# Embedding, selective scan and a mixture-of-experts feed-forward: expert gate weights streamed per tile, B in PSUM, a gating product on GpSimd, router scores token by token

## The chip, the core and the metric

The kernel runs on one core of one Trainium2 chip. The metric is device time in microseconds (us) of one execution; the profile is of one further execution of the same kernel. The engines are TensorE (PE, with its weight loads listed apart as PEld), VectorE (DVE), ScalarE (ACT), GpSimd (POOL) and SyncE (SP), which here only issues DMAs.

## The reference, cut to what matters

Four sequences, each of 37 image tokens and 512 text tokens of width 256, pass one selective-scan layer (state size 16) and one mixture-of-experts layer (8 experts, the best 2 per token, 2 shared experts, hidden width 512). All in float32.

```python
# scan layer, per token t, channel d, state n
A_bar = exp(delta[t, d] * A[d, n])
h     = A_bar * h + (delta[t, d] * x[t, d]) * B[t, n]
y     = sum_n h * C[t, n] + D[d] * x[t, d]          # then residual, layer norm
# feed-forward
ffn(x, w1, w2, w3) = silu(x @ w1.T) * (x @ w3.T) @ w2.T
out = x + sum over the 2 shared experts of ffn(...) + sum over the 2 chosen experts of gate * ffn(...)
scores = x @ router_w.T + expert_bias               # the 2 largest of 8 choose the experts
```

## The kernel before, in words

**Stages.** After a start of some 40 us the kernel scans five segments: segment 0 holds the image tokens of all four sequences (148 columns), segments 1 to 4 the text tokens of one sequence each (512 columns). Then follows a transition, in which tokens are sorted by expert, and a routed stage of 39 tiles of 128 sorted rows, each tile belonging to one expert.

**A scan step.** A segment has 2 halves of the channels (h), 4 groups of states (q) and 4 channel blocks (j); one (h, q) is a unit. A text segment has 8 units of 4 steps, 32 steps. A step handles 128 partitions x 512 columns: ACT writes the decay exp(delta*A) into PSUM (L980, two buffers), DVE forms the product (delta*x)*B into a ring of 10 SBUF buffers (`product`, L1185) and scans over it (L1201), POOL multiplies the states by C (L624), and PE sums a finished unit over the states (`scan_sums`, L735). B and C go through DRAM: ACT copies them to `bcT`, a DMA stores them to `bc_rows`, four DMAs load them back, repeated over the partitions, into `bc` (`load_bc`, L497); `repeated` holds delta and delta*x, repeated in the same way.

**What sets the order.** Every engine visits the same numbered places: place n is step n, and the tables BEFORE, PLANS and AFTER put the other work of neighbouring segments at places (a pair like `"up": (15, 30)` spreads its items over places 15 to 29 of each segment). At place n DVE runs scan n-1 and product n+1, ACT decay n, POOL the multiplication n-2, PE the sum of the unit that ended at n-3. Each engine's queue is strictly in order, so an item that waits holds up all that stands behind it. The items of the segment before that matter here: `x2trans` (transposed normed tokens to `x2T`), `scores` and `logits` (router: a product of 8 rows x 512, a bias on ACT, transposes back), `up` (PE: two products `up1` and `up3` per hidden block j, 8 blocks, L860; ACT: tanh of half of up1, L1106), `gate` (DVE: `tanh_h` = (tanh+1)*up1, L1322, then `gated` = that times up3, L1329) and, in the segment after, `down` (PE, L870). In segment 0's and 1's time there is also `embed` work for later sequences.

**PSUM.** Eight banks: 2 for decays, 2 for the sums y (`p_y`, by half), 4 for all else, handed round in the order of the items (`fill`, `BANKS = 4`). PE waits for a bank until its last reader has released it.

**Transition.** After the last scan DVE chooses experts and computes slots, POOL scatters the rows to DRAM (`sorted_x`, 36 indirect DMAs, L658), PE and DVE do the last segment's `up`, `gate` and `down`, DVE builds the tables of tiles (`find_rows`, end at L1446, semaphore `experts_ready`), and SP loads all weights of all experts into SBUF (`w1r`, `w3r`, `w2r`: 24 DMAs of 512 KB).

**A routed tile** (`tile(j)` of each engine). PE: `up(j)`, where the tokens `xgT` are stationary and the weights stream as the moving operand, 512 columns each (L901), into 2 banks each for w1 and w3; `xtrans(j+1)`; `down(j-1)` (L920); `gtrans(j)`, four transposes of `rgate` (L910). ACT: silu (L1134), the scaled output `ry` (L1120). DVE: `rgate` (L1455), copy of its transpose to `rgT` (L1459). POOL: a cast, `fetch_tile(j+2)` (gather, L688) and `put(j-1)` (an accumulating scatter to `out`, L606), which waits until the put before has landed (`y_out`).

## Time and profile before

| | us |
|---|---|
| median of 3 runs | 732.78 (732.74 to 735.11) |
| the profiled execution, its own time | 733.6 |
| its span from first to last instruction | 731.8 |
| PE busy | 584.1 (80%) |
| DVE busy | 461.3 (63%) |
| POOL busy | 412.3 (56%) |
| ACT busy | 251.8 (34%) |

The profiled execution took 0.8 us more than the median, and 1.8 us of it lie outside its span. A busy share is a mean over stages with different limits, so the rows below are read by stage. Times of rows are us from the start of the span; an operation printed as `MATMUL ... x4` counts hardware records, of which a float32 matmul has two and a transpose one. The end of a matmul is modelled, so its pace is read from the starts of records that follow each other, not from their durations.

### The profile page before, as it was taken

The page shows a single profiled execution, that of the slowest core. Times are in us where ns is not written, and L with a number is a line of the kernel's source. Part 1 is how long each engine was busy: PE and PEld are TensorE (multiplying, and loading weights), DVE is VectorE, ACT ScalarE, POOL GpSimd, SP SyncE. Part 2 cuts the span into 40 slices and gives each one's busy share as a digit, 9 for nine tenths or more (in the row PEclk, how much of TensorE's full clock was granted, in tenths as well). Part 3 has the DMA queues.
Part 4 walks back from the last instruction along what each step waited for, and adds up shares of the span by engine and source line. Part 5 has one row for each costly group of instructions (what it writes and reads, how often), then busy time and mean ns, then how long its engine had stood idle before and what let it go on. Part 6 is the DMA issues. An engine that isn't in the chain of part 4 may idle for free.

```text
span 731.8 us, 8525 instructions
## 1 busy us (share of the span) xinstructions
PE 584.1 (80%) x2194; PEld 324.6 (44%) x2194; DVE 461.3 (63%) x842; ACT 251.8 (34%) x521; POOL 412.3 (56%) x355
## 2 busy tenths in 40 slices
PE   3851665785599976969499699859999999999992
PEld 2520422542144632327133464536666666666661
DVE  4348688999999999999989855703322332332220
ACT  0356446444644357333433121012222222222220
POOL 3117768667856558567766457714455544444542
PEclk9975658897899997998699899979999999999997
DMA  6035773416061241605300049922222333222222
GB/s 158 0 102 102 208 238 53 102 59 144 14 116 57 74 108 15 133 29 146 86 1 0 0 153 396 375 89 44 45 43 44 47 50 51 44 45 44 44 45 31
DMA packets 35263, 64.66 MB, mean 88 GB/s; under 512 B 6549, under 2 KB 21525, under 8 KB 34831
## 3 DMA queue, kind: packets, MB, share of 16 engines
q1 hardware_dynamic: 22844, 47.26, 24.4%
q0 software_dynamic: 10592, 15.86, 11.4%
q10 hardware_dynamic: 1778, 0.96, 0.6%
q8 instruction: 22, 0.36, 0.2%
q14 instruction: 27, 0.21, 0.1%
HBM read 35.65 MB, written 12.47 MB: 66 GB/s over the span
## 4 chain that ended last, share of the span: by engine, by line
PE 51%; DVE 19%; issue 13%; POOL 7%; ACT 4%; DMA 3%; DVEq 1%; SPq 1%; POOLq 0%; ACTq 0%
PE psum L901 18%; PE psum L920 9%; PE psum L860 7%; DVE ring L1185 6%; DVE ring L1201 5%; POOL sorted_x L658 5%; PE psum L870 3%; PE psum L735 3%; PE psum L910 2%; PE psum L800 2%; DVE gated L1329 1%; DVE tanh_h L1322 1%; DVE stat L1228 1%; PE psum L891 1%; PE psum L838 1%
## 5 line engine op out<-in xcount | busy, mean ns | idle before, releaser
L624 POOL TENSOR_TENSOR ring<-ring,bc 128x512 f32<-128x512 f32 (+1 forms) x144 | 210.9, 1473 | 91.5 <-DVE ring L1201 77.0
L1201 DVE TENSOR_TENSOR_SCAN ring<-psum,after_image,ring 128x512 f32<-128x512 f32 x128 | 163.3, 1277 | 11.6 <-DVE gated L1329 6.9
L980 ACT ACTIVATE psum<-repeated,a_neg 128x512 f32<-128x512 f32 (+1 forms) x160 | 98.5, 626 | 80.7 <-DVE ring L1201 80.6
L606 POOL DMA_INDIRECT out<-ry,aim x39 | 62.0, 1590 | 111.9 <-ACT ry L1120 96.0
L1185 DVE TENSOR_TENSOR ring<-repeated,bc 128x512 f32<-128x512 f32 x128 | 99.7, 779 | 5.0 <-issue 5.0
L1455 DVE TENSOR_TENSOR rgate<-rsilu,psum 128x512 f32<-128x512 f32 x39 | 26.8, 688 | 93.6 <-PE psum L901 93.6
L735 PE MATMUL psum<-ring,red 128*32 128x512 f32 (+1 forms) x320 | 53.2, 707 | 38.1 <-POOL ring L624 38.0
L920 PE MATMUL psum<-w2r,rgT 128*128 x312 | 73.9, 380 | 1.5 <-DVE rgT L1459 1.5
L901 PE MATMUL psum<-w1r,xgT 128*128 x156 | 73.7, 595 | 0.2
L901 PE MATMUL psum<-w3r,xgT 128*128 x156 | 73.3, 592 | 0.0
L870 PE MATMUL psum<-w2s,gated 128*128 128x256 f32 (+1 forms) x288 | 70.1, 405 | 2.7 <-DVEq L1332 2.7
L860 PE MATMUL psum<-x2T,w3s 128*128 128x512 f32 (+1 forms) x160 | 66.7, 540 | 6.4 <-DVE tanh_h L1322 6.4
L860 PE MATMUL psum<-x2T,w1s 128*128 128x512 f32 (+1 forms) x160 | 69.3, 557 | 2.8 <-DVE tanh_h L1322 2.8
L1459 DVE COPY rgT<-psum 128x512 f32<-128x512 f32 x39 | 27.0, 692 | 62.7 <-PE psum L910 62.7
L870 PEld LDWEIGHTS psum<-w2s,gated 128*128 128x128 f32 (+1 forms) x288 | 56.6, 200 | 21.1 <-issue 11.2
L920 PEld LDWEIGHTS psum<-w2r,rgT 128*128 128x128 f32 x312 | 56.2, 190 | 7.8 <-issue 1.7
L688 POOL DMA_INDIRECT xg<-sorted_x,fetch x41 | 44.0, 1074 | 12.5 <-issue 7.7
L1134 ACT ACTIVATE rsilu<-psum 128x512 f32<-128x512 f32 x39 | 23.3, 598 | 71.2 <-PE psum L901 71.2
L636 POOL TENSOR_TENSOR rstd<-var_eps,minus_half 128x4 f32<-128x4 f32 (+3 forms) x13 | 11.7, 902 | 63.1 <-DVE var_eps L1217 63.1
L860 PEld LDWEIGHTS psum<-x2T,w3s 128*128 128x128 f32 x160 | 29.4, 196 | 38.4 <-issue 29.2
L901 PEld LDWEIGHTS psum<-w3r,xgT 128*128 128x128 f32 x156 | 29.6, 190 | 37.3 <-issue 37.3
L860 PEld LDWEIGHTS psum<-x2T,w1s 128*128 128x128 f32 x160 | 28.5, 198 | 35.4 <-issue 28.6
(183 smaller groups left out, 728.8 us busy)
## 6 DMA issues: line engine op xcount, KB each, us to landing
repeated<-steps_in SPq DMA_DIRECT2D x32, 512.0 KB, 8.5
bc<-bc_rows SPq DMA_DIRECT2D x16, 512.0 KB, 4.1
w1r<-in_w SPq DMA_DIRECT2D x8, 512.0 KB, 9.1
w3r<-in_w SPq DMA_DIRECT2D x8, 512.0 KB, 13.9
w2r<-in_w SPq DMA_DIRECT2D x8, 512.0 KB, 11.6
out<-h_all SPq DMA_DIRECT2D x4, 512.0 KB
repeated<-steps_in SPq DMA_DIRECT2D x8, 148.0 KB, 3.7
w1s<-in_sw SPq DMA_DIRECT2D x1, 1024.0 KB, 11.2
```

Source lines behind the costliest of these rows:

```text
L606: pool.indirect_dma_start(a["out"], bass.IndirectOffsetOnAxis(ap=aim[:, j:j + 1], axis=0), ry[:, j % 2, :], None, bounds_check=TOKENS + SP ...
L624: nc.gpsimd.tensor_tensor(r, r, c, ALU.mult).then_inc(hc_ready, 1)
L658: pool.indirect_dma_start(sorted_x, bass.IndirectOffsetOnAxis(ap=slot[k][0:n, t:t + 1], axis=0), x2_all[0:n, t, :], None).then_inc(scatter ...
L688: pool.indirect_dma_start(xg[:, j % 3, :], None, sorted_x, bass.IndirectOffsetOnAxis(ap=fetch[:, j:j + 1], axis=0), bounds_check=BLANKS + ...
L735: ins = nc.tensor.matmul(p_y[h % 2][32 * j:32 * j + 32, 0:w], red[:, :], spot(i)[:, m * w:(m + 1) * w], start=(q == 0), stop=(q == NQ - 1) ...
L860: last = nc.tensor.matmul(f[:, 0:w], ws[:, k, e, m * P:(m + 1) * P], x2T[:, k, 0:w], start=(k == 0), stop=(k == KD - 1))
L870: last = nc.tensor.matmul(f[0:n, 0:D], gated[:, j, k * n:(k + 1) * n], w2s[:, m, e, :], start=(j == 0), stop=(j == NSH * KH - 1))
L901: last = nc.tensor.matmul(psum[:, bank, :], xgT[:, j % 2, k, :], w[:, k, bass.ds(ex, 1), :], start=(k == 0), stop=(k == KD - 1))
L920: last = nc.tensor.matmul(psum[:, 7, 0:D], rgT[:, j % 2, m, :], w2r[:, m, bass.ds(ex, 1), :], start=(m == 0), stop=(m == KH - 1))
L980: ins = nc.scalar.activation(out, src, ACT.Exp, scale=a_neg[:, h, j, q:q + 1])
L1185: v.tensor_tensor(spot(n), repeated[:, h, js[0], TXT:2 * TXT], bc[:, q, 0:TXT], ALU.mult).then_inc(bx_ready, 1)
L1201: v.tensor_tensor_scan(r, decay[i % 2][:, 0:len(js) * WIDTH[s]], r, start, ALU.mult, ALU.add).then_inc(state_ready, 1)
```

## The change

Four things are changed together.

1. **Routed stage.** The gate and up weights of the experts are no longer resident. Before each tile a DMA of 1024 KB brings w1 and w3 of that tile's expert (`wr`, 3 buffers), issued by SP two tiles ahead; the first three wait for `experts_ready`. They are now the stationary operand and the tokens the moving one: 16 products of 128 columns in the place of 4 of 512. Their result is already transposed, so `gtrans` and the copy to `rgT` go; DVE's product writes `rgT` itself. `w2r` stays resident.
2. **B in PSUM.** For each unit a matmul with a 0/1 matrix (`pick_b`) repeats the B rows of `bcT` over the partitions in a PSUM bank (`spread`, two banks by turns), and DVE's product reads that. Only C goes through DRAM. `p_y` has one bank in the place of two, `fill` three in the place of four.
3. **Shared gate.** For all segments but the last, ACT copies up3 from PSUM to `gated`, DVE does its first product alone, and POOL multiplies `gated` by `tanh_h` (`mix`, places 17 to 31).
4. **Router.** For each 128 tokens, two products with `x2T` stationary and the router weights (8 columns) moving, plus one for the bias; `scores` and its ACT step go.

```diff
-BANKS = 4
+BANKS = 3
+WBUF = 3
-BEHIND = {"ytrans": (6, 8), "norm2": (8, 13), "second": (10, 16), "up": (15, 30), "gate": (16, 31)}
+BEHIND = {"ytrans": (6, 8), "norm2": (8, 13), "second": (10, 16), "up": (15, 30), "gate": (16, 31), "mix": (17, 32)}
...
+                elif x[0] == "mix":
+                    s, j = x[1:]
+                    pool.wait_ge(raised, n + 1)
+                    taken(pool, ("up3", s, j))
+                    nc.gpsimd.tensor_tensor(gated[:, j, 0:w], gated[:, j, 0:w], tanh_h[:, n % 2, 0:w],
+                                            ALU.mult).then_inc(gated_ready, 1)
...
+            def spread(u):
+                s, q = u // (DH * NQ), u % NQ
+                w = WIDTH[s]
+                pe.wait_ge(bc_ready, s + 1)
+                if u >= 2:
+                    pe.wait_ge(bx_ready, min(n for n in UNIT_STARTS if UNIT_STARTS[n] == u - 1))
+                nc.tensor.matmul(p_b[u % 2][:, 0:w], pick_b[:, q, :], bcT[:, s % 2, 0:w],
+                                 start=True, stop=True).then_inc(b_spread, 1)
             def scan_sums(n):
+                if n in UNIT_STARTS and UNIT_STARTS[n] + 1 in range(2, SEGS * DH * NQ):
+                    spread(UNIT_STARTS[n] + 1)
...
-                    if q == 0 and s * DH + h >= 2:
-                        pe.wait_ge(y_ready, s * DH + h - 1)
+                    if q == 0 and s * DH + h:
+                        pe.wait_ge(y_ready, s * DH + h)
...
                     for k in range(len(tiles_of(s))):
-                        last = nc.tensor.transpose(f[0:n, k * E:(k + 1) * E], scoreT[:, k * n:(k + 1) * n], ident[0:E, 0:E])
+                        taken(pe, ("x2trans", s, k))
+                        out = f[0:n, k * E:(k + 1) * E]
+                        for h in range(KD):
+                            nc.tensor.matmul(out, x2T[:, h, k * n:(k + 1) * n], router[:, h, :], start=(h == 0), stop=False)
+                        last = nc.tensor.matmul(out, ones[0:1, 0:n], ebias[:, :], start=False, stop=True)
...
             def up(j):
-                for w, bank in ((w1r, 1 + j % 2), (w3r, 3 + j % 2)):
-                    for k in range(KD):
-                        last = nc.tensor.matmul(psum[:, bank, :], xgT[:, j % 2, k, :],
-                                                w[:, k, bass.ds(ex, 1), :], start=(k == 0), stop=(k == KD - 1))
+                pe.wait_ge(wr_in[j % WBUF], 16 * (j // WBUF + 1))
+                for g, bank in ((0, 1 + j % 2), (1, 3 + j % 2)):
+                    for m in range(KH):
+                        for k in range(KD):
+                            last = nc.tensor.matmul(psum[:, bank, m * P:(m + 1) * P],
+                                                    wr[:, j % WBUF, g, k, m * P:(m + 1) * P],
+                                                    xgT[:, j % 2, k, :], start=(k == 0), stop=(k == KD - 1))
...
     (ACT, item "up", after the tanh)
+                    if s < SEGS - 1:
+                        f = full(("up3", s, j))
+                        nc.scalar.copy(gated[:, j, 0:w], f[:, 0:w]).then_inc(bank_free[bank_of(("up3", s, j))], 1)
...
     (SP)
+            def load_weights(j):
+                if j >= WBUF:
+                    sp.wait_ge(up_done, 2 * (j - WBUF + 1))
+                ex = sp.value_load(tile_expert[0:1, j:j + 1], min_val=0, max_val=E - 1)
+                sp.dma_start(wr[:, j % WBUF, :, :, :].rearrange("p g k c -> p (g k c)"),
+                             a["w13"][bass.ds(ex, 1), :, :].rearrange("e p c -> p (e c)")
+                             ).then_inc(wr_in[j % WBUF], 16)
```

PE in the routed stage, one tile from `xtrans` on, before:

```order
L891 MATMUL psum<-ident,xg 128x128 x2
L918 TENSOR_LOAD tile_expert
L918 ISA x2
L920 ISA
L920 MATMUL psum<-w2r,rgT 128x256
...
L910 MATMUL psum<-ident,rgate 128x128 x4
L898 TENSOR_LOAD tile_expert
L898 ISA x2
```

and in the changed kernel, from `up` on:

```order
L941 MATMUL psum<-xgT,wr 128x128 x16
L930 MATMUL psum<-ident,xg 128x128 x2
L950 TENSOR_LOAD tile_expert
L950 ISA x2
L952 ISA
L952 MATMUL psum<-w2r,rgT 128x256
```

The four transposes are gone from behind `down`, and `up` reads no register any more.

ACT at the first `up` items of segment 3, before (L1106 is the tanh, L980 a decay):

```order
L1106 ACT_TABLE_LOAD
L1106 ACTIVATE tanh_h<-psum 128x512
L980 ACTIVATE psum<-repeated,a_neg 128x512
L1106 ACTIVATE tanh_h<-psum 128x512
L980 ACTIVATE psum<-repeated,a_neg 128x512 x2
L1106 ACTIVATE tanh_h<-psum 128x512
```

and in the changed kernel (L1131 is the tanh, L1137 the copy of up3, L1012 a decay):

```order
L1131 ACT_TABLE_LOAD
L1131 ACTIVATE tanh_h<-psum 128x512
L1137 COPY gated<-psum 128x512
L1012 ACTIVATE psum<-repeated,a_neg 128x512
L1131 ACTIVATE tanh_h<-psum 128x512
L1137 COPY gated<-psum 128x512
L1012 ACTIVATE psum<-repeated,a_neg 128x512 x2
```

A copy that waits for up3 now stands between each tanh and the decay behind it. On POOL, one `mix` (L688 of the changed kernel) stands behind every second multiplication by C from place 17 on.

## Rows read from the trace of the kernel before

**Rows 1.** Windows: PE, PEld, DVE, ACT, POOL busy us, granted clock, DMA share, GB/s.

```profile
82.00:162.00 80.00, 55.66 (x250) 32.01 (x250) 72.90 (x102) 40.15 (x85) 59.59 (x44) 0.79 0.48 127
162.00:251.00 89.00, 69.69 (x245) 32.17 (x244) 86.86 (x113) 44.19 (x82) 60.84 (x44) 0.88 0.32 74
251.00:336.00 85.00, 67.91 (x228) 30.64 (x228) 79.35 (x112) 39.23 (x68) 55.21 (x39) 0.88 0.35 77
336.00:412.00 76.00, 58.97 (x206) 27.11 (x205) 71.37 (x97) 28.55 (x48) 49.62 (x33) 0.87 0.21 49
...
489.00:724.00 235.00, 228.36 (x859) 140.43 (x857) 70.56 (x196) 55.97 (x116) 111.38 (x117) 1.00 0.29 47
```

**Rows 2.** Timeline of PE in the routed stage: start, us, engine, line, operation.

```profile
604.91 1.88 PE L901 MATMUL psum<-w1r,xgT 128*128 x4
...
608.35 0.38 PE L891 MATMUL psum<-ident,xg 128*128 128x128 f32 x2
608.57 1.89 PE L920 MATMUL psum<-w2r,rgT 128*128 x8
610.29 0.60 PE L910 MATMUL psum<-ident,rgate 128*128 128x128 f32 x4
610.73 0.59 PE L901 MATMUL psum<-w1r,xgT 128*128 x1
```

**Rows 3.** Timeline of PE: records of 148 and of 32 columns.

```profile
134.83 0.67 PE L860 MATMUL psum<-x2T,w3s 128*128 128x148 f32 x4
135.33 0.27 PE L763 MATMUL psum<-ident,rows 128*128 128x128 f32 x1
...
441.09 0.39 PE L884 MATMUL psum<-both,ones 128*128 128x32 f32 x2
441.31 1.10 PE L860 MATMUL psum<-x2T,w1s 128*128 128x512 f32 x2
```

**Rows 4.** DMA issues: count, KB each where known, median us to landing.

```profile
w1s<-in_sw SPq DMA_DIRECT2D x1, 1024.0 KB, 11.2
...
out<-ry,aim POOLq DMA_INDIRECT x39, 3.8
...
sorted_x<-x_all,slot POOLq DMA_INDIRECT x36, 5.8
```

**Rows 5.** Groups by line and form: busy us, mean ns, idle before.

```profile
L624 POOL TENSOR_TENSOR ring<-ring,bc 128x512 f32<-128x512 f32 x128 | 196.2, 1541 | 77.2 <-DVE ring L1201 77.0
...
L1185 DVE TENSOR_TENSOR ring<-repeated,bc 128x512 f32<-128x512 f32 x128 | 99.7, 779 | 5.0 <-issue 5.0
...
L1329 DVE TENSOR_TENSOR gated<-tanh_h,psum 128x512 f32<-128x512 f32 x32 | 22.0, 687 | 4.1 <-PE psum L860 3.2
```

**Rows 6.** The instructions of L1185: ns min/median/max, first and last start.

```profile
L1185 DVE TENSOR_TENSOR ring<-repeated,bc x128: 658/666/7134, 79.0 to 410.3; 128x512 f32<-128x512 f32 x128
```

**Rows 7.** Windows of L1185 alone, segment 2: its busy us.

```profile
162.00:251.00 89.00, 31.16 (x33) 0.88 0.32 74
```

**Rows 8.** Timeline in segment 2: DVE's longest product, and POOL meanwhile.

```profile
197.61 7.13 DVE L1185 TENSOR_TENSOR ring<-repeated,bc 128x512 f32<-128x512 f32 x1
...
199.26 1.26 POOL L624 TENSOR_TENSOR ring<-ring,bc 128x512 f32<-128x512 f32 x1
```

**Rows 9.** Timeline in segment 3: two scan steps and a gate on DVE.

```profile
309.31 1.28 DVE L1201 TENSOR_TENSOR_SCAN ring<-psum,after_image,ring 128x512 f32<-128x512 f32 x1 [0.21 <-DVE gated L1329]
...
313.58 0.69 DVE L1329 TENSOR_TENSOR gated<-tanh_h,psum 128x512 f32<-128x512 f32 x1
...
314.48 1.28 DVE L1201 TENSOR_TENSOR_SCAN ring<-psum,after_image,ring 128x512 f32<-128x512 f32 x1 [0.21 <-DVE gated L1329]
```

**Rows 10.** Windows while `up` runs in segment 2; columns as in rows 1.

```profile
210.00:250.00 40.00, 37.57 (x139) 19.23 (x138) 38.26 (x47) 17.62 (x33) 23.62 (x16) 1.00 0.30 78
```

**Rows 11.** Timeline of the end of the transition.

```profile
473.85 0.14 DVE L1446 CAST tile_count<-eend 1x1 int32<-1x1 f32 x1
...
480.16 1.05 POOL L688 DMA_INDIRECT xg<-sorted_x,fetch  x1 [4.25 <-DMA sorted_x<-x_all,slot]
```

More of the change, by code:

```diff
@@ L185, in schedule @@
         "ytrans": [("ytrans", last, k) for k in range(KT)], "norm2": [("stats2", last)] + [("norm2", last, k) for k in range(KT)],
-        "second": [("x2trans", last, k) for k in range(KT)] + [("scores", last), ("logits", last)],
+        "second": [("x2trans", last, k) for k in range(KT)] + [("logits", last)],
         "down": [("down", last - 1, k) for k in range(2, KT)], "first_tile": [("first_tile",)],
@@ L362, in embed_scan_moe @@
         decay = [psum[:, k, :] for k in range(2)]
-        p_y = [psum[:, 2 + k, :] for k in range(2)]
-        fill = [psum[:, 4 + k, :] for k in range(BANKS)]
+        p_b = [psum[:, 2 + k, :] for k in range(2)]
+        p_y = psum[:, 4, :]
+        fill = [psum[:, 5 + k, :] for k in range(BANKS)]
         ids_in = sem("ids_in")
@@ L376, in embed_scan_moe @@
         routed_in = sem("routed_in")
+        wr_in = [sem(f"wr_in{k}") for k in range(WBUF)]
         rows_in = [sem(f"rows_in{k}") for k in range(KT)]
@@ L379, in embed_scan_moe @@
         bc_out = sem("bc_out")
[L380 removed]
+        c_in = [sem(f"c_in{q}") for q in range(NQ)]
         zero_out = sem("zero_out")
@@ L1499, in constants @@
     c["red"] = red
+    pick_b = np.zeros((2 * N, NQ, P), f)
+    for p in range(P):
+        for q in range(NQ):
+            pick_b[(p % NS4) * 2 * NQ + 2 * q, q, p] = 1
+    c["pick_b"] = pick_b
     valid = np.ones((P, IT), f)
```

163 lines of the change are left out of this document (78 added, 85 removed).

## The prediction

> **What bounds the kernel now.** I read the windows by stage first [rows 1], then the timeline inside the stages with the largest share, then single lines, and last the DMAs. From 489 us on the routed stage has PE busy 228 of 235 us at full clock while no other engine is busy for half of it, so PE's own work per tile sets 235 us of the span. In the four text segments (82 to 412 us) DVE is busy 310.5 of 330 us and PE 252.2, so DVE sets the pace on average. In the stretches where `up` runs PE is nearly full too: 37.6 of 40 us in segment 2 [rows 10]. A gain on DVE can therefore be kept only where PE has room. The transition (412 to 489 us) hangs on POOL's chain of scatters and on what follows it: the last scatter is waited for 4.25 us, then the first gather starts at 480.16 [rows 11].
>
> **Routed stage.** A tile takes 610.73 - 604.91 = 5.82 us: `up` 3.44 (to 608.35), `xtrans` 0.22, `down` 1.72, `gtrans` 0.44 [rows 2]. `gtrans` goes: -0.44. `up` has 8 records of 512 columns now (0.43 each) and 32 of 128 columns afterwards, each with its own weight load. The trace has no real matmul of 128 columns, so its pitch is bounded from both sides: 148 columns take 0.50/4 = 0.125 us each, 32 columns 0.22/2 = 0.11 [rows 3], transposes of 128 columns 0.44/4 = 0.11 [rows 2]. The 256 columns of `down` (1.72/8 = 0.215) and the 148 give the same 0.00084 us per column, which makes 0.108 for 128; so I take 0.11, with 0.125 as the bad end. `up` becomes 32 x 0.11 = 3.52, the tile 3.52 + 0.22 + 1.72 = 5.46, and 38 periods save 38 x 0.36 = 13.7 us. By 0.125 the tile is 5.94 and the stage loses 4.6; by 0.108 it saves 16. DVE's copy to `rgT` goes from a queue that was idle anyway. The last tile saves nothing more, as its put waits for the put before.
>
> The records of 148 columns follow each other at the time that their columns need, though each brings new 128x128 weights [rows 3]: the loads are hidden. The Trainium skill ("TensorE: Matmul & The Clock Gate", The mechanism) says that a weight load overlaps matmuls in flight only when the row group differs, and these all use every row. By that rule load and matmul would add up here; the row speaks against it, and it is the last rival below.
>
> **Weights per tile.** 1024 KB per 5.46 us has to arrive; the load for tile j+2 is issued when `up(j-1)` ends, 12 us before its use. Three loads of 1024 KB landed within 11.2 us of issue in segment 1 [rows 4], so one takes 3.7, and PE doesn't wait in the steady state. Cost taken: nothing, covered by two tiles of PE work. The first three loads come behind `experts_ready` (473.85, rows 11), beside the last scatters and the first gather, while before the weights were nearly all in by then. With the DMAs saturated a scatter landed after 5.8 us [rows 4], the last one after 4.3: 1.5 us later, and perhaps as much for the gather. Bounds 0 and 3, taken +2.
>
> **Text segments, DVE.** (a) The second gate product leaves DVE for 24 blocks of 512 columns at 0.687 [rows 5] = 16.5, and 8 of 148 columns, estimated at 0.3 = 2.4. (b) The product L1185 reads two SBUF operands. Its median is 0.666, its mean 0.779, its longest 7.13 [rows 5, 6, 8]: DVE stands still while POOL does four operations and more of 1.26 us in a row. The excess is 99.7 - 128 x 0.666 = 14.5 us, most of it in segment 2 (31.2 for 32 products that need 21.3) [rows 7]. L1329 has one operand in PSUM, runs beside the same POOL work and has mean 0.687 over 32: it never stalls [rows 5]. With B in PSUM the product should be like it: 128 x 0.687 = 87.9, so -11.8. The other end is that the stalls stay: +2.7. Sum (a) + (b): -30.7 on DVE.
>
> **Text segments, PE.** 32 `spread` matmuls of 2 records at 0.43 add 27.5. The router adds 24 records at 0.11 = 2.6 and loses 4 of 0.43 and 4 of 0.11 = 2.2 per segment: +0.5. PE goes from 252 to about 282 us. In segment 2's stretch of rows 10 four spreads (3.4) on 37.6 fill the 40 us: there nothing is gained.
>
> **POOL and ACT.** `mix` adds 24 x 1.26 and 8 short ones, about 34 us. But L624 takes 1.541 on average and 1.26 where no product runs beside it [rows 5, 8]; without that contention 128 x 0.28 = 36 us go. Net nothing: 225 of some 310 us, no bound. ACT gets 24 copies of about 0.6 us (28.55/48 per operation in segment 4, rows 1); it is half idle. The new wait is one of order: the copy waits for up3, 1.72 us behind up1, and the next decay stands behind it, for which DVE's scan waits. Two decay buffers cover that while PE is a block ahead, not at the first two blocks of a segment, where PE is late. I cost it at the gain of those two gates.
>
> **What is kept.** In segment 3 two steps and a gate take 314.48 - 309.31 = 5.17 us, all DVE [rows 9]; afterwards 5.17 - 0.69 + 0.04 = 4.52, while PE needs 3.44 for `up`, 0.43 for half a spread and about 0.5 for half a sum, 4.4: a tie. So six of eight gates give 0.65: 3.9, with the small stalls 4. Segment 4 the same less those, 3.5; segment 1 (small blocks, PE 56 of 80 busy) 3. Segment 2 before 210 us: the stalls of 31.2 - 22.0 = 9.2, of which PE (some 31 of 48 us busy) lets 8 through. Sum 18.5 of the 30.7; bounds 0 and 27. With `fill` at three banks and `p_y` at one, PE runs less far ahead; its unit sums wait for y only where DVE is behind. I put nothing on it, and it is the first rival.
>
> **The sum**, against the profiled execution's own time: 733.6 - 18.5 - 13.7 + 2 = 703.4. That execution is 0.8 above the median of the runs, so 702.6; I say 703.
>
> **Rivals.**
> 1. *Nothing is kept in the segments*: three banks, the single y bank and the copy ahead of the decays give PE and DVE new waits that eat the 18.5 (0.6 us on each of 32 gates would). For it: PE full where `up` runs [rows 10], 94% of 300 us in the sum. Against it: the 7.13 us stall goes whatever the banks do. Time 733.6 - 13.7 + 2 - 0.8 = 721, up to 730 if it overshoots by half.
> 2. *Slower: the put chain becomes the bound.* A put may start only when the one before has landed, 3.8 us after its issue [rows 4]; a tile of 5.46 leaves 1.6. The weight stream shares the DMA engines. At 5.8 (a scatter under full load) a tile is 5.9 and the stage gains nothing; behind a whole weight transfer it is 3.8 + 3.7 = 7.5. It decides from 5.4 on, and makes the kernel slower from about 6.2. At 6.6, halfway, 38 x 0.8 = 30 are lost: 733.6 - 18.5 + 2 + 30 - 0.8 = 746. Against it: a transfer starts at the end of `up`, some 3 us ahead of the put, so they mostly miss each other. The Trainium skill ("DMA: Bandwidth & Descriptors", Queues, rings and completion order) says that an engine goes round its queues packet by packet, by which the put would wait for single packets, not for a transfer.
> 3. *The records of 128 columns take 0.125*: 38 x 0.12 lost in the place of 13.7 won, 721.
> 4. *More is kept*, 27 in the segments and 16 in the routed stage: 691.
> 5. *Weight loads add up with the matmuls*: the 32-column pitch of 0.11 is a load's, so 32 x 0.22 = 7.0, a tile of 8.9, 38 x 3.1 lost: about 835.
>
> **Chances.** Forecast (692 to 716) 0.70; rival 1 0.14, of which 0.04 ends within 0.5% of before; rival 2 0.06; rival 3 0.04; rival 4 0.04; rival 5 0.02. 0.5%, 3.7 us, is about what a measurement of this kernel can tell from no change. Faster: 0.70 + 0.10 + 0.04 + 0.04 = 0.88; same 0.04; slower 0.06 + 0.02 = 0.08. The range 692 to 724 holds the forecast, rival 3 and half of rival 1.
>
> **What would show it.** A period of 5.4 to 5.5 us between `up`s, with put landings under 5.3; a DVE product with mean and maximum near 0.69; POOL's multiplication by C at 1.26; segment 2 at 79 to 82 us in the place of 88; PE above 90% busy there. Wrong: DVE waiting for ACT's decays behind the copies, PE waiting for banks before `up`, puts that wait for their predecessor, PE waiting for `wr`.

## Result and profile after

The changed kernel takes 731.47 us (median of 19 runs, 727.93 to 740.87); the kernel before, timed beside it, 735.39 (19 runs, 732.22 to 738.83). The ratio is 0.9944, 95% interval 0.9921 to 0.9968. The forecast was 703, range 692 to 724. The changed kernel is faster by 0.3 to 0.8%, and its time lies outside the range. The ratios here and below are of runs in the faster of two states, so they are not exactly the quotients of the medians.

The page of the changed kernel, busy time and the chain that ended last:

```profile
PE 621.4 (85%) x3124; PEld 418.9 (57%) x3124; DVE 399.6 (55%) x771; ACT 262.8 (36%) x548; POOL 404.0 (55%) x387
PE 55%; DMA 10%; DVE 10%; issue 9%; POOL 9%; ACT 5%; SPq 1%; POOLq 0%; DVEq 0%; ACTq 0%
```

DVE fell from 461 to 400 us as intended, so work did leave it. PE rose by 37, and a tenth of the chain now consists of DMAs (3% before). The windows are cut at this kernel's own stages: four text segments from first scan to first scan (the fourth to the start of its last scan), the transition to the first routed `up`, then to the last. Columns as in [rows 1]:

```profile
79.20:158.40 79.20, 65.69 (x275) 36.33 (x274) 68.06 (x95) 42.03 (x92) 54.31 (x52) 0.79 0.47 117
158.40:248.10 89.70, 81.14 (x274) 38.02 (x273) 71.21 (x103) 47.24 (x89) 60.58 (x52) 0.87 0.30 62
248.10:331.30 83.20, 77.74 (x269) 37.78 (x268) 72.34 (x105) 42.37 (x76) 55.10 (x47) 0.92 0.33 66
331.30:406.10 74.80, 66.79 (x237) 31.98 (x237) 65.82 (x90) 32.14 (x56) 49.74 (x41) 0.91 0.20 46
406.10:486.40 80.30, 64.09 (x244) 42.16 (x244) 40.19 (x132) 10.30 (x21) 42.45 (x42) 0.91 0.47 159
486.40:709.10 222.70, 213.67 (x1590) 202.30 (x1589) 42.53 (x153) 53.92 (x112) 105.60 (x112) 0.99 0.78 221
```

In the text segments PE is now busy for 89 to 93% of segments 2 to 4 and DVE for 79 to 88%: PE is now the busier of the two. In the routed stage PE is busy 96% of the time (over 99% before), and the DMA engines are busy 78% of it (29% before).

Stages in us, from the starts of scans and of routed `up`s in the traces; "segments" is the sum of the four, from the first text scan to the end of the last scan:

| profiled kernel | start | segments | transition | first to last routed up | rest |
|---|---|---|---|---|---|
| before | 81.9 | 331.4 | 75.7 | 221.3 | 21.5 |
| changed | 79.2 | 328.2 | 79.0 | 222.7 | 22.1 |
| forecast of the difference | 0 | -18.5 | +2 | -13.7 | 0 |
| measured | -2.7 | -3.3 | +3.3 | +1.4 | +0.6 |

The start differs by chance. It lay between 80.2 and 83.8 us in four kernels whose code up to there is that of before, and between 79.2 and 86.2 in the kernels below that spread B in PSUM. So stages are compared below, and total times only with their intervals. Two terms of the sum failed, by 15 us each.

**DVE's product** no longer stands still (L1216 of the changed kernel; duration ns min/median/max):

```profile
L1216 DVE TENSOR_TENSOR ring<-repeated,psum x128: 652/661/689, 75.6 to 404.3; 128x512 f32<-128x512 f32 x128
```

The median is close to that of [rows 6] (666), and the 7.13 us maximum is gone. But the idle time in front of the scans (busy, mean ns | idle before) has grown from 11.6 to 38.4 us:

```profile
L1233 DVE TENSOR_TENSOR_SCAN ring<-psum,after_image,ring 128x512 f32<-128x512 f32 x128 | 163.6, 1279 | 38.4 <-ACT psum L1012 34.9
```

DVE waits 34.9 us for ACT's decays, where it waited 4.3 before. Where this begins, in the middle of segment 2, ACT and DVE:

```profile
198.41 1.28 ACT L1131 ACT_TABLE_LOAD   x1
198.42 1.28 DVE L1233 TENSOR_TENSOR_SCAN ring<-psum,after_image,ring 128x512 f32<-128x512 f32 x1 [3.77 <-ACT psum L1012]
...
202.16 0.60 ACT L1131 ACTIVATE tanh_h<-psum 128x512 f32<-128x512 f32 x1 [2.47 <-PE psum L899]
...
203.95 0.59 ACT L1137 COPY gated<-psum 128x512 f32<-128x512 f32 x1 [1.20 <-PE psum L899]
204.43 0.70 ACT L1012 ACTIVATE psum<-repeated,a_neg 128x512 f32<-128x512 f32 x1
...
205.16 1.28 DVE L1233 TENSOR_TENSOR_SCAN ring<-psum,after_image,ring 128x512 f32<-128x512 f32 x1 [1.62 <-ACT psum L1012]
```

ACT stands at the tanh and then at the copy until PE has made up1 and up3; the decay that the scan needs is behind them.

**Gates.** PE in segment 3, where `up` runs:

```profile
297.46 1.98 PE L899 MATMUL psum<-x2T,w1s 128*128 128x512 f32 x4
...
299.29 1.88 PE L899 MATMUL psum<-x2T,w3s 128*128 128x512 f32 x4
...
301.10 1.06 PE L778 MATMUL psum<-ring,red 128*32 128x512 f32 x8
...
302.09 0.70 PE L899 MATMUL psum<-x2T,w1s 128*128 128x512 f32 x1
```

One `up` takes 3.64 us to the next matmul, a unit sum 0.99, a spread 1.05 where one stands in its place (from 305.72 to 306.77; sum and spread alternate). PE has no gap, and an `up` comes every 4.65 us; before, DVE set the pace with 5.17 a gate [rows 9].

**Routed stage.** 26 of the 38 periods are 5.52 us (5.82 before). The other twelve, one of them shorter, add 12.9 us to 38 x 5.52. In one of them, POOL and PE:

```profile
549.32 1.07 POOL L717 DMA_INDIRECT xg<-sorted_x,fetch  x1 [0.16 <-issue]
...
555.37 0.44 PE L930 MATMUL psum<-ident,xg 128*128 128x128 f32 x2 [1.02 <-DMA xg<-sorted_x,fetch]
```

PE is ready for the gathered rows 5.0 us after the gather was issued and gets them after 6.05. Between issue and need a gather has 5.63 us in the median (6.23 before); here it had less, since the put ahead of it in POOL's queue had itself waited for a put that took 5.0 us to land. The first of these waits costs more than its length: PE waits 2.0 us around 496, the granted clock is 0.57 (the lower level, 1.2 GHz, for most of it) from 498 to 502, and the next `up` takes 4.58 us in the place of 3.57. The landings (us min/median/max) of the gathers in the whole stage, changed kernel:

```profile
DMA to landing us min/median/max: 2.8/3.5/7.1
```

and before:

```profile
DMA to landing us min/median/max: 2.7/2.9/3.9
```

### The profile page after: what moved, and what is told of

Its sections match the earlier page's. It is cut to its first block, busy times and chain, and to the rows that moved or that the text cites. A ratio compares the mean times of both kernels' runs of the same rounds, so it can differ in the third digit from the quotient of the medians.

```text
span 731.2 us, 10293 instructions
## 1 busy us (share of the span) xinstructions
PE 621.4 (85%) x3124; PEld 418.9 (57%) x3124; DVE 399.6 (55%) x771; ACT 262.8 (36%) x548; POOL 404.0 (55%) x387
## 4 chain that ended last, share of the span: by engine, by line
PE 55%; DMA 10%; DVE 10%; issue 9%; POOL 9%; ACT 5%; SPq 1%; POOLq 0%; DVEq 0%; ACTq 0%
PE psum L941 13%; PE psum L899 13%; PE psum L952 8%; DMA xg<-sorted_x,fetch 5%; POOL sorted_x L679 5%; PE psum L778 4%; PE psum L909 3%; DVE ring L1233 3%; PE psum L762 3%; DVE ring L1216 3%; DMA out<-ry,aim 2%; ACT psum L1012 1%; PE psum L845 1%; POOL ring L645 1%; PE psum L885 1%
## 5 line engine op out<-in xcount | busy, mean ns | idle before, releaser
L645 POOL TENSOR_TENSOR ring<-ring,c_rows 128x512 f32<-128x512 f32 (+1 forms) x144 | 175.2, 1223 | 77.0 <-DVE ring L1233 63.0
L1233 DVE TENSOR_TENSOR_SCAN ring<-psum,after_image,ring 128x512 f32<-128x512 f32 x128 | 163.6, 1279 | 38.4 <-ACT psum L1012 34.9
L941 PEld LDWEIGHTS psum<-xgT,wr 128*128 128x128 f32 x1248 | 146.6, 193 | 2.8 <-ACT xgT L1159 0.7
L941 PE MATMUL psum<-xgT,wr 128*128 128x128 f32 x1248 | 146.8, 276 | 0.5 <-ACT xgT L1159 0.5
L1492 DVE TENSOR_TENSOR rgT<-rsilu,psum 128x512 f32<-128x512 f32 x39 | 26.8, 688 | 182.5 <-PE psum L941 182.5
L1012 ACT ACTIVATE psum<-repeated,a_neg 128x512 f32<-128x512 f32 (+1 forms) x160 | 97.6, 628 | 35.0 <-DVE ring L1233 34.9
L1216 DVE TENSOR_TENSOR ring<-repeated,psum 128x512 f32<-128x512 f32 x128 | 84.8, 663 | 1.4 <-issue 1.4
L952 PE MATMUL psum<-w2r,rgT 128*128 x312 | 75.5, 385 | 4.6 <-issue 3.0
L899 PE MATMUL psum<-x2T,w1s 128*128 128x512 f32 (+1 forms) x160 | 73.5, 586 | 2.6 <-DVE tanh_h L1354 2.6
L899 PE MATMUL psum<-x2T,w3s 128*128 128x512 f32 (+1 forms) x160 | 67.7, 549 | 0.8 <-DVE tanh_h L1354 0.8
L909 PEld LDWEIGHTS psum<-w2s,gated 128*128 128x128 f32 (+1 forms) x288 | 53.3, 189 | 22.5 <-issue 14.1
L778 PE MATMUL psum<-ring,red 128*32 128x512 f32 (+1 forms) x320 | 47.2, 670 | 14.9 <-POOL ring L645 14.8
L899 PEld LDWEIGHTS psum<-x2T,w1s 128*128 128x128 f32 x160 | 29.8, 209 | 46.8 <-issue 40.5
L899 PEld LDWEIGHTS psum<-x2T,w3s 128*128 128x128 f32 x160 | 30.9, 205 | 32.3 <-issue 31.2
L657 POOL TENSOR_TENSOR rstd<-var_eps,minus_half 128x4 f32<-128x4 f32 (+3 forms) x13 | 11.4, 880 | 64.9 <-DVE var_eps L1249 64.9
L762 PE MATMUL psum<-bcT,pick_b 32*128 32x512 f32 (+1 forms) x80 | 45.7, 657 | 1.1 <-DVE ring L1216 1.1
L1159 ACT COPY xgT<-psum 128x256 f32<-128x256 f32 x39 | 14.5, 372 | 86.6 <-PE psum L930 86.6
L679 POOL DMA_INDIRECT sorted_x<-x_all,slot x36 | 36.6, 1018 | 12.9 <-issue 10.4
## 6 DMA issues: line engine op xcount, KB each, us to landing
w1s<-in_sw SPq DMA_DIRECT2D x1, 1024.0 KB, 11.2
w3s<-in_sw SPq DMA_DIRECT2D x1, 1024.0 KB, 11.6
```

The lines of the kernel that those rows point to most:

```text
L645: nc.gpsimd.tensor_tensor(r, r, c, ALU.mult).then_inc(hc_ready, 1)
L679: pool.indirect_dma_start(sorted_x, bass.IndirectOffsetOnAxis(ap=slot[k][0:n, t:t + 1], axis=0), x2_all[0:n, t, :], None).then_inc(scatter ...
L762: nc.tensor.matmul(p_b[u % 2][:, 0:w], pick_b[:, q, :], bcT[:, s % 2, 0:w], start=True, stop=True).then_inc(b_spread, 1)
L778: ins = nc.tensor.matmul(p_y[32 * j:32 * j + 32, 0:w], red[:, :], spot(i)[:, m * w:(m + 1) * w], start=(q == 0), stop=(q == NQ - 1), tile_ ...
L899: last = nc.tensor.matmul(f[:, 0:w], ws[:, k, e, m * P:(m + 1) * P], x2T[:, k, 0:w], start=(k == 0), stop=(k == KD - 1))
L909: last = nc.tensor.matmul(f[0:n, 0:D], gated[:, j, k * n:(k + 1) * n], w2s[:, m, e, :], start=(j == 0), stop=(j == NSH * KH - 1))
```

## Experiments

Each kernel is compared with the kernel before, timed beside it. Short diffs are against the kernel that is named.

### Routed stage: stream, gathers or puts?

**routed_only**: before, with part 1 of the change.

```diff
-                        last = nc.tensor.matmul(psum[:, bank, :], xgT[:, j % 2, k, :],
-                                                w[:, k, bass.ds(ex, 1), :], start=(k == 0), stop=(k == KD - 1))
+                            last = nc.tensor.matmul(psum[:, bank, m * P:(m + 1) * P],
+                                                    wr[:, j % WBUF, g, k, m * P:(m + 1) * P],
+                                                    xgT[:, j % 2, k, :], start=(k == 0), stop=(k == KD - 1))
...
-                gtrans(j)
```

> The kernel before with the routed stage of the changed kernel alone (weights of each tile streamed as stationary operand, no gtrans); the segments are those of before. In the changed kernel 28 of 38 periods between the starts of two ups are 5.52 us and the rest are longer, 12.9 us in sum, while the gathers take up to 7.1 us from issue to landing (3.9 at most before). Theory (gathers delayed by the weight transfers): the same here, without the new segments: periods of 5.52 with 10 to 16 us of longer ones, the stage from the first up to the last 219 to 226 us (221.3 before), the time within 0.5% of before. Rival (the routed stage only suffered from something that the new segments left behind, a late start or full queues): the stage takes 38 x 5.52 = 210 us, and the time is 10 us, 1.4%, below before.

Ratio 1.0038 (1.0009 to 1.0066). Stage 220.4 us, of which 10.7 are beyond 38 x 5.52, in eight long periods; transition 79.2. The routed part alone makes the kernel no faster, and loses by itself what it should gain: the theory holds.

**routed_still**: routed_only with three loads in all; it leaves out the weight stream, so most tiles use other experts' weights.

```diff
             def next_weights(j):
-                if 0 < j <= RT - WBUF:
-                    load_weights(j + WBUF - 1)
+                pass
```

> routed_only, but only the first three tiles load weights; all later tiles use these three buffers again, so it leaves out the weight stream and computes later tiles with weights of the wrong expert. Theory (the stream's transfers delay gathers and puts): gathers land after 2.7 to 3.9 us and puts after 3.7 to 4.1 as before, every period is 5.52, the stage takes 210 us, and the time is 1.5% below before. Rival (the long periods come from the shorter tile itself, since POOL's loop of put, cast and gather has less room in 5.52 than in 5.82): the long periods stay without the stream, the stage is above 215 us.

Ratio 0.9857 (0.9814 to 0.9899). Stage 208.8 us, gathers:

```profile
DMA to landing us min/median/max: 2.7/2.9/4.6
```

With the same matmuls and the same 5.52 us tile, but no stream, PE waits for no gather, though a gather has the same 5.63 us. The rival, too little room in the shorter tile, falls. The transition stays at 79.3: the first three loads are enough for that part.

**routed_ahead**: routed_only with gathers issued a tile earlier.

```diff
+XB = 4
...
-        xg = sb("xg", [P, 3, DR], where=route_mem)
+        xg = sb("xg", [P, XB, DR], where=route_mem)
...
-                if j + 2 < RT:
-                    fetch_tile(j + 2)
+                if j + XB - 1 < RT:
+                    fetch_tile(j + XB - 1)
```

> routed_only with four buffers for gathered tiles in the place of three, so that each gather is issued a whole tile (5.5 us) earlier against its use. Theory (late gathers make the long periods): all periods from the fourth on are 5.52, the stage takes 210 to 213 us, 9 to 12 less than in routed_only, ratio to before 0.985 to 0.99. Rival (the put chain: a put waits for the landing of the one before it, up to 6.1 us in the changed kernel): more than half of the long periods stay, the stage is above 216 us.

Ratio 0.9902 (0.9864 to 0.9939), stage 213.2. The gathers land no sooner:

```profile
DMA to landing us min/median/max: 2.8/3.9/7.4
```

yet seven of the eight long periods are gone: the routed stage is 7.2 us shorter than in routed_only. It is still 4.4 longer than in routed_still, and these 4.4 stand in one period of 10.01 us:

```profile
669.66 1.58 POOL L624 DMA_INDIRECT out<-ry,aim  x1 [2.04 <-DVE share L1472]
...
677.84 1.59 POOL L624 DMA_INDIRECT out<-ry,aim  x1 [5.15 <-ACT ry L1130]
...
679.80 1.08 POOL L706 DMA_INDIRECT xg<-sorted_x,fetch  x1 [0.16 <-issue]
...
686.66 0.44 PE L909 MATMUL psum<-ident,xg 128*128 128x128 f32 x2 [2.02 <-DMA xg<-sorted_x,fetch]
687.51 3.57 PE L931 MATMUL psum<-w2r,rgT 128*128 x8 [0.41 <-issue]
```

The put of 669.66 landed after 7.3 us. `ry`, the next put and the gather behind it in POOL's queue went out late for it, and that gather landed after 6.8 us. PE stood for 2.4 us, and `down` behind the wait ran at a granted clock of 0.50 to 0.54 and took 3.41 us to the next `up` in the place of 1.73. So the put chain reaches PE through the gathers.

It also eats the lead of the fourth buffer. Each gather should have a whole period more, 11.15 us, and that is the median in best_hold and hold_all below, where no period after the second is long. In routed_ahead it is 7.07. There POOL issues a put 0.8 us after its `ry` is ready until two puts, of 549.97 and 557.30, land after 6.4 and 7.2 us; from then on it issues them some 5 us after, until the end. A put that lands after 4.5 us, the median in this part, leaves POOL little to catch up with in a period of 5.52, as the next put starts only some 0.9 us after the landing (608.90, landed at 613.82, the next at 614.73). The rest behind the last `up` grew from 22.4 to 25.0. Why puts take 4.5 us once they are late (3.9 where they are not) stays open.

### Segments: which part pays?

**b_only** (part 2 alone), **mix_only** (part 3 alone), **b_mix** (both) and **router_only** (part 4 alone), each with the rest as before. Some of the lines that tell them apart, of parts 2, 3 and 4:

```diff
-                        v.tensor_tensor(spot(n), repeated[:, h, js[0], TXT:2 * TXT], bc[:, q, 0:TXT], ALU.mult).then_inc(bx_ready, 1)
+                        v.tensor_tensor(spot(n), repeated[:, h, js[0], TXT:2 * TXT], p_b[unit_of(n) % 2],
+                                        ALU.mult).then_inc(bx_ready, 1)
...
+                        nc.scalar.copy(gated[:, j, 0:w], f[:, 0:w]).then_inc(bank_free[bank_of(("up3", s, j))], 1)
+                    nc.gpsimd.tensor_tensor(gated[:, j, 0:w], gated[:, j, 0:w], tanh_h[:, n % 2, 0:w],
+                                            ALU.mult).then_inc(gated_ready, 1)
...
+                            nc.tensor.matmul(out, x2T[:, h, k * n:(k + 1) * n], router[:, h, :], start=(h == 0), stop=False)
```

> The kernel before with B spread into PSUM by TensorE alone (p_b, c_rows, three banks of fill, one bank for y); gates, router and routed stage as before. Four text segments took 80.6, 88.2, 85.4 and 77.3 us before, 331.5 in sum. Theory (a stall removed on DVE comes back as the next wait, as PE and ACT set the time in the middle of a segment, and the spreads add PE work): products at 0.66 with no stall, segments 328 to 334 in sum, segment 2 at 86 to 89, ratio 0.995 to 1.005. Rival (the stalls were on the path, as forecast): segment 2 at 81 or less, the sum at 320.

> The kernel before with the gates' second product on GpSimd alone (the copy of up3 on ACT, the mix on POOL); B stays in SBUF, so PE has no spreads. In the gate part of a segment PE then needs about 3.64 + 0.5 = 4.15 us a gate, DVE 4.5, against 5.17 before. Theory that PE and the spreads eat the gain in the changed kernel: without them this part runs at 4.5 to 4.7 a gate, segments 2 to 4 gain 3 to 5 us each. Rival (GpSimd's additional products stop DVE's product, whose two operands lie in SBUF, as in the 7.13 us stall of before): the product's mean goes from 0.78 to over 1.0, the gate stays at 5 us or more, no gain or a loss.

> B in PSUM and the mix on GpSimd together, with router and routed stage as before. Against segs_only (segments 326.1 us in sum) it differs by the router alone. Theory (the router token by token costs PE 5.7 us a segment at a low clock where the scores took about 2.2, just ahead of the first up, for which ACT's decays and DVE's scans wait): the segments are 3 us a segment shorter in 2 to 4, 316 to 319 in sum, ratio 0.98 to 0.985. Rival (PE's order or the up of the first gate holds the middle whatever the router does): within 3 us of 326.

> The kernel before with the router scores made token by token alone. 24 records with a weight load of 128x128 each take 5.7 us in segment 3 of the changed kernel (281.1 to 286.8), at a granted clock of 0.71. Theory: PE does 3.5 us more a segment at the place where the middle of the segment waits for it, so segments 2 to 4 are 1 to 3 us longer each, ratio 1.005 to 1.012. Rival (hidden, as DVE is late there anyway): no segment is longer by over 0.5 us, ratio 1.000.

And **segs_only**, parts 2 to 4 without part 1:

> The changed kernel with the routed stage of before: B in PSUM, the mix on GpSimd and the router token by token alone. By the trace of the changed kernel its segments gained 3.2 us and the start 2.7, and its transition lost 3.3, partly to the weight loads. Theory (the segments gain is small because PE, and ACT's queue in the middle of each segment, take the place of DVE): 727 to 730 against 733 to 735, a ratio of 0.991 to 0.995, with the routed stage at 5.82 a tile and the transition at 77. Rival (the segments were disturbed by the streaming part, for example by the smaller memory traffic or the order on SP): the forecast's gain of 18.5 shows here, a ratio of 0.975 to 0.98.

| | ratio (95%) | segment 1 | 2 | 3 | 4 | sum |
|---|---|---|---|---|---|---|
| before | 1 | 80.6 | 88.2 | 85.4 | 77.3 | 331.4 |
| b_only | 0.9914 (0.9885 to 0.9942) | 79.5 | 85.8 | 84.6 | 74.7 | 324.7 |
| mix_only | 0.9917 (0.9881 to 0.9953) | 80.8 | 85.0 | 85.0 | 72.4 | 323.1 |
| b_mix | 0.9854 (0.9813 to 0.9896) | 77.3 | 85.8 | 81.1 | 74.7 | 318.9 |
| router_only | 1.0078 (1.0045 to 1.0111) | 82.0 | 88.1 | 87.9 | 80.2 | 338.1 |
| segs_only | 0.9961 (0.9935 to 0.9987) | 77.5 | 89.4 | 83.2 | 76.0 | 326.1 |

- b_only: both expectations missed. The products take 662 ns in the mean, 689 at most. The stall's end is worth more than nothing (2.4 us in segment 2) and much less than its 7.13.
- mix_only: the segments gain 8.3, as the theory had it in segments 2 and 4 (3.2 and 4.8), but only 0.4 in segment 3. At the end of that one PE's `down` waits 1.2 us for the last `mix` and DVE 2.5 us for `down`. The transition is 1.9 longer as well. GpSimd's extra products slow DVE's product from 779 to 810 ns in the mean, and its own multiplication of 128x512 goes from 1541 to 1554; the rival falls.
- b_mix: the segments are shorter than with either part alone. The router is all that separates it from segs_only, by 7.2 us in the segments and 0.0107 in the ratio, and the intervals of the two ratios lie apart. In b_only and b_mix the `up`s of segment 3 start at the same times (39.2, 42.7, 47.3, 51.9, 56.6 us from its first scan), although DVE has 0.69 us more a gate in b_only: PE sets their pace.
- segs_only: 0.9961 is above the theory's range and far from the rival's. Without the streaming stage the segments gain little more than in the changed kernel (5.4 us against 3.3), so it is not what kept them back.
- router_only: slower by 0.8%. PE in segment 3 of the changed kernel, the router from 281.10:

```profile
281.10 0.86 PE L885 MATMUL psum<-router,x2T 128*128 128x8 f32 x4
281.89 0.59 PE L886 MATMUL psum<-ebias,ones 1*128 1x8 f32 x2
...
286.83 1.94 PE L778 MATMUL psum<-ring,red 128*32 128x512 f32 x8
```

and the window over it, columns as in [rows 1]:

```profile
281.10:286.80 5.70, 5.70 (x25) 5.53 (x24) 4.38 (x5) 0.97 (x2) 5.07 (x5) 0.50 0.00 0
```

24 records take 5.73 us at a granted clock of 0.50 (1.2 GHz): 0.24 each, where the forecast had 0.11. (The 0.71 of the expectation is the mean of a wider stretch, 268 to 288 us.) The scores before it, the same place of the kernel before:

```profile
284.75 2.71 PE L838 MATMUL psum<-x2T,router 128*8 128x512 f32 x3 [0.55 <-ACT x2T L1081]
...
287.26 1.06 PE L838 MATMUL psum<-x2T,router 128*8 128x512 f32 x1
...
289.81 0.41 PE L847 MATMUL psum<-ident,scoreT 8*128 8x8 f32 x4
```

are four records of 0.85 and four small ones, some 3.7 us, mostly at the same low clock (0.50, then 0.60). In router_only the first `up` of segments 3 and 4 starts 1.8 and 1.6 us later than before, and its eight records take 4.10 and 4.39 us from the first start to the last where they took 3.11, since more of them fall into the low clock. The two amounts make 2.8 and 2.9 us; the segments grew by 2.5 and 2.9.

**copy_late**: b_mix, with ACT's copy of up3 behind the next decay.

```diff
-                        nc.scalar.copy(gated[:, j, 0:w], f[:, 0:w])
+                        held.append((s, j))
...
+            def decay_then_copy(n):
+                scan_part(n)
+                while held:
+                    up3_copy(*held.pop())
```

> b_mix, but ACT copies up3 behind the next decay, not ahead of it. In b_mix DVE's scans wait 31.6 us for ACT's decays, in b_only, which has no copies, 14.7. Theory (the copy ahead of the decays makes these waits and they cost time in the segments): DVE's waits for decays fall under 20 us and the segments by 2 to 5 us from 318.9. Rival (in the gate part PE sets the pace, 4.65 us a gate, so that DVE waits for something in any case): the waits move to other instructions, or PE waits for banks, and the segments stay within 1 us of 318.9.

Ratio 0.9814 (0.9767 to 0.9861), which overlaps the interval of b_mix; segments 316.3. The scans' waits for decays:

```profile
L1249 DVE TENSOR_TENSOR_SCAN ring<-psum,after_image,ring 128x512 f32<-128x512 f32 x128 | 163.4, 1277 | 28.1 <-ACT psum L1011 21.5 <-DVE tanh_h L1370 4.9 <-ACT after_image L1019 1.7
```

They fall from 31.6 to 21.5, and ten microseconds fewer waits give 2.6 in the segments, all in segment 3, where the first `up` starts 2.5 us earlier; the `up`s stay 4.65 us apart. Most of that waiting cost nothing.

**old_router**: the changed kernel with `scores` back and nothing else altered.

> The changed kernel with the router alone undone (scores in one product of 512 columns and transposes), three gather buffers as in the changed kernel. Theory (the router costs what segs_only and b_mix differ by, 0.9961 - 0.9854 = 0.0107, 7.9 us, and this adds to the rest of the change): 723.5 us, ratio 0.981 to 0.987 against 0.9944 for the changed kernel. Rival (the parts don't add up, since the streaming stage hides or eats it): 0.990 or above.

Ratio 0.9893 (0.9850 to 0.9936): between theory and rival. Its profile shows the segments at 319.1, 9.1 less than in the changed kernel. The interval and that of the changed kernel still overlap, so the size of the router's cost inside the whole stays open below some 9 us; its sign is shown by router_only and by b_mix against segs_only. One reason for the wide interval is that the late gathers come and go: 5.4 us of long periods here, 12.9 and 10.7 in two kernels with the same routed code.

### A version that beats both

**best_ahead**: old_router with the four gather buffers of routed_ahead.

> The changed kernel with two things altered: the router as before (scores, then transposes) and a fourth buffer for gathered tiles. If the parts add up, it gains what b_mix gained (ratio 0.985) and what routed_ahead gained (0.990): 717 us, ratio 0.973 to 0.980, with the routed stage at 211 to 214 us. Rival (the parts share one bound, such as the transition, which hangs on POOL): one gain hides the other, ratio 0.985 or above.

Ratio 0.9745 (0.9707 to 0.9784), 718.04 us: the gains add up. Stage 213.2. Here too POOL falls a period behind, after two puts that land after 6.4 and 6.9 us: a gather has 7.09 us in the median, and the rest is 25.3.

**best_hold** and **best_put_first**, each against best_ahead:

```diff
+            load_weights(0)
+            sp.wait_ge(xg_in[0], 16)
-            for j in range(WBUF):
+            for j in range(1, WBUF):
                 load_weights(j)
```

```diff
+                if j:
+                    put(j - 1)
                 if j + XB - 1 < RT:
                     fetch_tile(j + XB - 1)
-                if j:
-                    put(j - 1)
```

> best_ahead, but the weights of tiles 1 and 2 are loaded only after the first gather has landed; those of tile 0 are still loaded at once. The transition from the last scan to the first routed up took 75.7 us before and 79.0 to 79.2 in all kernels that stream. Theory (three loads of 1024 KB beside the last scatters and the first gather make both late): the transition falls to 76 to 77.5 and the time by 2 us. Rival (it is late for another reason, as the first load alone is enough to delay them or PE waits for weights): 78.5 or more, or PE waits for the weights of tile 1.

Ratio 0.9772 (0.9707 to 0.9838). Last scatter to first gather stays 7.19 us, gather to transpose falls to 2.96; transition 79.0. So the rival holds: one load is enough to delay the scatters' landing. In this profile POOL stayed in time: a gather has 11.15 us, puts land after 4.0 in the median, the stage has no long period (208.7), and the rest is 22.3. Its segments, 323.7 with the code of best_ahead (318.9), show what chance does to a profile.

> best_ahead, but GpSimd issues the put of a tile ahead of the next gather. In routed_ahead the puts landed after 4.5 us (3.8 before), POOL waited 22.6 us in 7 places for the put before, and the end after the last up took 25.0 us against 21.5. Theory (gather and put share the descriptors' engine and the queues, so the gather just ahead lengthens the put): puts land after 4.0 or less, the end is 22 us, the stage 210 to 212. Rival (the weight stream lengthens the puts, whatever the order): 4.4 us or more, no change in the time.

Ratio 0.9843 (0.9787 to 0.9899), if anything slower than best_ahead. The puts land after 3.9 us in the median and the rest is 22.5, as the theory said, with the stage at 211.8. But best_hold and hold_all have the same without this order, so the order is not shown to be the reason. And it has a price that the theory left out: a gather now stands behind the put of its turn and has 5.68 us in the median, as with three buffers, and PE waits for gathers again (0.73 us, in a period of 7.16).

**hold_all** also holds back the first load; against best_ahead:

```diff
             sp.wait_ge(experts_ready, 1)
-            for j in range(WBUF):
+            for part, (t0, t1) in enumerate(PARTS):
+                sp.wait_ge(scattered[part], 16 * TOPK * (t1 - t0))
+            load_weights(0)
+            sp.wait_ge(xg_in[0], 16)
+            for j in range(1, WBUF):
                 load_weights(j)
```

> best_hold, with the weights of tile 0 held back too, until all scatters have landed. In best_hold the time from the last scatter's issue to the first gather stayed at 7.2 us (5.2 before), and from that gather to PE's transpose fell from 4.3 to 2.96 us. Theory (one load of 1024 KB beside the last scatters is enough to delay their landing): last scatter to first gather 5.0 to 5.4 us, then 4.3 to the transpose, as load 0 now runs beside the gather, the transition 2 us shorter than in best_ahead, 77.4. Rival (the loads of w2r or the order of the tables make the gather late): 7.2 us stay.

Ratio 0.9716 (0.9675 to 0.9757), **712.80 us**, the lowest median here, with an interval that overlaps best_ahead's. POOL, SP and PE in its transition:

```profile
464.79 0.96 POOL L685 DMA_INDIRECT sorted_x<-x_all,slot  x1 [0.30 <-issue]
468.10 1.05 POOL L723 DMA_INDIRECT xg<-sorted_x,fetch  x1 [2.35 <-DMA sorted_x<-x_all,slot]
468.30 7.50 SPq L597 DMA_DIRECT2D wr<-in_w  x3
...
473.70 0.66 PE L942 MATMUL psum<-ident,xg 128*128 128x128 f32 x2 [10.11 <-DMA xg<-sorted_x,fetch]
```

The first gather starts 3.3 us after the last scatter (7.45 in the changed kernel, 5.2 before) and PE's transpose 5.6 after that; the transition is 76.2. What the scatters won, the gather gave back in part; it landed after 5.5 us, with load 0 beside it. The profile is 9.7 us shorter than best_ahead's: 3.3 in the transition, and 7.6 in the stage (208.7) and the rest (22.2), where POOL stayed in time. The routed code alone does not decide whether it stays in time: hold_all_late, with the same, fell behind.

**hold_all_late**: hold_all with the copies behind the decays.

> hold_all with the copies of up3 behind the next decay, as in copy_late. copy_late against b_mix was 0.9814 to 0.9854, with overlapping intervals, and a profile 2.6 us shorter in the segments, all in segment 3. Theory (the copy's place is worth 2 to 3 us): 2 to 3 us below hold_all. Rival (PE's 4.65 us a gate decides and the 2.6 us were chance): within 1 us of hold_all.

Ratio 0.9727 (0.9679 to 0.9775): within 1.1 thousandths of hold_all. In the profiles the segments are again 2.6 us shorter (316.5 against 319.1), once more by segment 3. The difference repeats in the profile and doesn't show in the times: POOL fell behind here (stage 210.6, rest 25.3), and the transition took 77.6.

## Why the prediction was wrong, point by point

- **What bounds the kernel**: right. PE in the routed stage and near full where `up` runs, DVE on average elsewhere.
- **Tile period**: right within 0.06. 5.52 measured, 5.46 forecast; the records of 128 columns take 0.112 us, their weight loads are hidden, and rivals 3 and 5 fall. By the period alone 38 x 0.30 = 11.4 us would have gone.
- **"Weights per tile ... Cost taken: nothing, covered by two tiles of PE work"**: the step that failed in the routed stage. PE never waited for `wr`, as forecast. But the forecast asked only whether the weights and the puts come in time, and the stream delayed the **gathers**, which had some 5.6 us and needed up to 7.1: +12.9 us, the waits and the low clock behind the longest of them together. routed_still and routed_ahead show it. The load itself was read too small. The three loads of [rows 4] each landed within 11.2 us of their own issue, but went out at 90.84, 94.06 and 96.26, so from the first issue to the last landing (107.2), beside other transfers, it is 5.45 us a load, not 3.7; in the stream one takes 4.7 at least and 5.5 in the median. [rows 4] had scatters at 5.8 us under full DMAs and in the stage the forecast used that for puts alone.
- **Rival 2, puts**: its bound on the period did not come. Puts landed after 3.9 us in the median and 6.1 at most, and the period stayed at 5.52. But its mechanism is there in a form that it did not name: a put that lands late delays the gather behind it on POOL, and with four buffers late ones put POOL a period behind for good (routed_ahead, best_ahead).
- **Transition, +2**: right in kind, +3.3. 2.2 at the scatters, 1.3 at the gather; hold_all takes 2.8 of it back.
- **DVE -30.7**: right; in the segments and the transition DVE's busy time fell by 33 us (350.7 to 317.6 in the windows), the product has mean 663 ns, maximum 689, and POOL's multiplication takes 1.27. **POOL net zero**: right, 267.8 to 262.2 in the same windows.
- **PE +30** (27.5 of spreads, 0.5 of router a segment): too small, 39.7 in the windows of segments and transition.
- **Router, "+0.5 per segment"**: the step that failed in the segments. The row [rows 3] of 0.11 was at full clock; the router stands where the clock is granted at one half, and the first `up` stands behind it. It costs 7.2 us by the segments of segs_only and b_mix, 6.7 by router_only. Single profiles of the same code can differ by 4.8 there (best_hold), but the ratios say the same: 0.0107 and 0.0078, 7.9 and 5.7 us. [rows 1] had a clock of 0.88 as the mean of segment 2, so the low stretch could have been looked for.
- **"What is kept", 18.5**: without the router 12.5 (b_mix). By segment 3.3, 2.4, 4.3, 2.6 against 3, 8, 4, 3.5: only **segment 2** is off. There the forecast let 8 us of stalls through since PE had 17 of 48 us free. In before PE had used the stall: the first `up` came at 40.3 us of the segment, and in b_mix it comes at 37.8, so 2.5 us are kept. Then the `up`s, 5.15 us apart before in that segment (44.6 to 75.5 for six), come 5.45 apart (41.4 to 74.1). The spreads do that: b_only has the same 5.45, and mix_only, which has none, 5.07. A gate of 4.65 where 4.52 was forecast is 0.2 us of an `up` (3.64, not 3.44) and 0.1 of a spread.
- **Rival 1, nothing kept in the segments**: this is what happened in the sum (-3.3), but not by its mechanisms. Of the 15.2 us that are missing, the router, which the rival did not name, makes 7.2, segment 2 and small misses 6.0, and 2.1, between segs_only and the changed kernel, stay open; single profiles differ by more. The rival's own mechanisms are there (34.9 us of scans waiting for decays), and copy_late shows that most of these waits were free. Three banks did not hurt: PE's matmuls of `up` (L899) wait 3.4 us in all for a bank.
- **Segment 2 at 79 to 82 us, PE above 90% busy**: 89.7 and 90%.

## What to carry to other kernels

A new stream of large DMAs has to be checked against the room of every small DMA that runs beside it, not only against its own due time. An extra buffer gives only the lead that the engine issuing the transfers can keep: look at when it issues them, not only at how many buffers there are. Price a PE item at the clock that is granted at its place, and at what stands behind it: many small matmuls in a half-clock stretch ahead of a waiting chain cost twice. A stall taken from one engine is worth only what the engine that waited beside it can use.

## What was not expected of the hardware

- PE was busy for all of 281.10 to 286.80 us with 24 small records, and the granted clock stayed at 0.50. It was still 0.50 from 286.8 to 289.7, 0.87 to 291.0, and full from 296 on, with `up` running.
- Three loads of 1024 KB issued beside scatters and gathers put off the first gather by 2.2 us and its landing by 1.3, and one such load alone did nearly as much to the scatters (7.19 us from the last one to the first gather) as three (7.45 to 7.78).
- A float32 DVE product with one operand in PSUM never took over 689 ns in 128 cases, beside the kind of GpSimd work beside which the one with both operands in SBUF had stood for 7.13 us; and GpSimd's multiplications of 128x512 took 1538 and 1554 ns in the mean in the two kernels that kept both operands in SBUF (router_only, mix_only), 1272 in b_only and b_mix.
- The stream slowed the gathers without queueing them behind it: its loads landed after 5.5 us in the median all through the stage, and half of the gathers still landed within 3.5 us, 0.6 more than before. The Trainium skill ("DMA: Bandwidth & Descriptors", Queues, rings and completion order) has an engine go round its queues packet by packet, with which this agrees. Without the stream no gather took over 4.6 us (routed_still), with it up to 7.1.
- A short wait costs more than itself on PE. After 2.4 us without work the granted clock fell from 1.00 to between 0.50 and 0.54 for 3.4 us (routed_ahead, 687.5 to 690.9), though PE was busy again, and was back at 1.00 from 690.9. After 1.4 us without work (changed kernel, at 555) it stayed at 1.00.
